# Moving the ternary weight quantization of a transformer layer from the feed-forward stage into the attention stages

## What was changed

A class `Feeder` quantizes the same 192 tiles in the same eight VectorE operations, one tile at each call of `step`. It is called after each of the 64 chunks of the K projection, after each of the 32 chunks of the V projection, and six times in each of the 16 heads of the attention. A tile goes through a load (GpSimd's queue), the eight operations, a DMA transpose (ScalarE's queue for even tiles, SyncE's for odd ones) and a store of the transposed tile (SyncE's queue) to `wgqt` or `wptdram`. The feeder has two tile buffers `qb`, and transposes into `qquot` for even and `qm2` for odd tiles; these two are also the temporaries of the eight operations. The feed-forward block no longer quantizes: in both halves it loads transposed tiles from `wgqt` with plain DMAs on GpSimd's queue. The additions of the bias after the Q and K matmuls move from VectorE to ScalarE. The order of the feed-forward matmuls stays as it was.

```diff
+    qb = [at("qb%d" % i, [128, D], BF16, o=KA0 + i * D * 2) for i in range(2)]
+    qquot = at("qquot", [128, D], BF16, o=KA0 + 2 * D * 2)
+    qm2 = at("qm2", [128, D], BF16, o=KA0 + 3 * D * 2)
+    qpt = [qquot, qm2]
...
-            return e.tensor_scalar(Qbig[:, cc * TQ:(cc + 1) * TQ],
-                                   PS[:, par * 1024: par * 1024 + TQ],
-                                   bq_t[:, cc:cc + 1], None, AL.add)
-        te = P.op("dve", evq, deps=[tq, t_bq])
+            return e.activation(Qbig[:, cc * TQ:(cc + 1) * TQ],
+                                PS[:, par * 1024: par * 1024 + TQ],
+                                AF.Identity, bias=bq_t[:, cc:cc + 1])
+        te = P.op("act", evq, deps=[tq, t_bq])
...
+    class Feeder:
+
+        N_GU = 2 * FFH // 128
+        N_WP = DB * (FFH // D)
+
+        def __init__(self):
+            self.n = self.N_GU + self.N_WP
+            self.i = 0
+            self.load_tok = {}
+            self.buf_free = [[qbig_done], [qbig_done2]]
+            self.chain = [qbig_done]
+            self.qpt_st = [qbig_done, qbig_done2]
+            self.last = {}
+
+        def _load(self, i):
+            par = i % 2
+            if i < self.N_GU:
+                srcap = wgu_d[i * 128:(i + 1) * 128, :]
+            else:
+                t, sub = (i - self.N_GU) // (FFH // D), (i - self.N_GU) % (FFH // D)
+                srcap = wp_d[t * 128:(t + 1) * 128, sub * D:(sub + 1) * D]
+            self.load_tok[i] = P.dma(
+                "pool", "dga%d" % par,
+                (lambda e, srcap=srcap, par=par:
+                 e.dma_start(out=qb[par][:, :], in_=srcap)),
+                deps=self.buf_free[par])
+            self.last["dga%d" % par] = self.load_tok[i]
+
+        def step(self, k=1):
+            for _ in range(k):
+                if self.i >= self.n:
+                    return
+                i = self.i
+                self.i += 1
+                for j in (i, i + 1):
+                    if j < self.n and j not in self.load_tok:
+                        self._load(j)
+                par = i % 2
+                ip = i % 2
+                b = qb[par]
+                ng = D // 64
+                t1 = P.op("dve", (lambda e, b=b: e.tensor_reduce(
+                    qgs[:, 0:ng],
+                    b[:, :].rearrange("p (g s) -> p g s", s=64),
+                    AX.X, AL.add, apply_absolute_value=True)),
+                    deps=[self.load_tok[i]] + self.chain)
+                t2 = P.op("dve", (lambda e: e.tensor_scalar(
+                    qgc[:, 0:ng], qgs[:, 0:ng], 1.0 / 64, None, AL.mult)),
+                    deps=[t1])
+                t3 = P.op("dve", (lambda e: e.tensor_scalar(
+                    qgs[:, 0:ng], qgc[:, 0:ng], 1e-8, None, AL.max)),
+                    deps=[t2])
+                t4 = P.op("dve", (lambda e: e.reciprocal(
+                    qgr[:, 0:ng], qgs[:, 0:ng])), deps=[t3])
+                t5 = P.op("dve", (lambda e, b=b: e.tensor_tensor(
+                    qquot[:, :].rearrange("p (g s) -> p g s", s=64),
+                    b[:, :].rearrange("p (g s) -> p g s", s=64),
+                    qgr[:, 0:ng].unsqueeze(2).broadcast_to([128, ng, 64]),
+                    AL.mult)), deps=[t4, self.qpt_st[0]])
+                t6 = P.op("dve", (lambda e: e.tensor_scalar(
+                    qm2[:, :], qquot[:, :], -0.5, None, AL.is_lt)),
+                    deps=[t5, self.qpt_st[1]])
+                t7 = P.op("dve", (lambda e: e.scalar_tensor_tensor(
+                    qm2[:, :], qquot[:, :], 0.5, qm2[:, :],
+                    AL.is_gt, AL.subtract)), deps=[t6])
+                t8 = P.op("dve", (lambda e, b=b: e.tensor_tensor(
+                    b[:, :].rearrange("p (g s) -> p g s", s=64),
+                    qm2[:, :].rearrange("p (g s) -> p g s", s=64),
+                    qgs[:, 0:ng].unsqueeze(2).broadcast_to([128, ng, 64]),
+                    AL.mult)), deps=[t7])
+                self.chain = [t8]
+                tq_eng, tq_sem = (("act", "dqt0") if ip == 0
+                                  else ("sync", "dqt1"))
+                tp = P.dma(tq_eng, tq_sem,
+                           (lambda e, b=b, ip=ip: e.dma_start(
+                               out=qpt[ip][:, :].rearrange(
+                                   "p (k r) -> p k r", k=DB),
+                               in_=b[:, :], transpose=True)),
+                           deps=[t8, self.qpt_st[ip]])
+                self.last[tq_sem] = tp
+                self.buf_free[par] = [tp]
+                if i < self.N_GU:
+                    def stg(e, i=i, ip=ip):
+                        return e.dma_start(
+                            out=wgqt[i * 128:(i + 1) * 128, :],
+                            in_=qpt[ip][:, :])
+                    ts_ = P.dma("sync", "dqs%d" % ip, stg, deps=[tp])
+                else:
+                    t, sub = (i - self.N_GU) // (FFH // D), (i - self.N_GU) % (FFH // D)
+                    def stw(e, t=t, sub=sub, ip=ip):
+                        dst = wptdram[sub * D:(sub + 1) * D,
+                                      t * 128:(t + 1) * 128]
+                        dst = dst.rearrange("(k p) r -> p k r", p=128)
+                        return e.dma_start(
+                            out=dst, in_=qpt[ip][:, :].rearrange(
+                                "p (k r) -> p k r", k=DB))
+                    ts_ = P.dma("sync", "dqs%d" % ip, stw, deps=[tp])
+                self.qpt_st[ip] = ts_
+                self.last["dqs%d" % ip] = ts_
+
+        def finish(self):
+            while self.i < self.n:
+                self.step(1)
+            return [t for t in self.last.values()] + self.chain
+
+    feeder = Feeder()
...
-                return e.tensor_scalar(kvst[par][:, 0:SW],
-                                       PS[:, par * 512:par * 512 + SW],
-                                       bk_t[:, h:h + 1], None, AL.add)
-            te = P.op("dve", evk, deps=[tk, t_bk, kst_par[par]])
+                return e.activation(kvst[par][:, 0:SW],
+                                    PS[:, par * 512:par * 512 + SW],
+                                    AF.Identity, bias=bk_t[:, h:h + 1])
+            te = P.op("act", evk, deps=[tk, t_bk, kst_par[par]])
             kev_par[par] = te
...
             k_stores.append(ts_)
+            feeder.step(1)
...
             v_stores.append(ts_)
+            feeder.step(1)
...
             d_last = tav
+            if gsb % 2 == 0 and gsb <= 12:
+                feeder.step(1)
...
+    feeder_done = feeder.finish()
...
-        te = P.op("dve", eva, deps=[to, ac_par[par]] + bvbo_done)
+        te = P.op("dve", eva, deps=[to, ac_par[par]] + bvbo_done +
+                  (feeder_done if rc < 2 else []))
...
-    def quant_tile(dst_bf, deps):
-        ng = D // 64
...
-            if sh == 0:
-                bg, bu = wnat[par * 2], wnat[par * 2 + 1]
-                tg = P.dma("pool", "dg%d" % (par * 2),
-                           (lambda e, j=j, bg=bg: e.dma_start(
-                               out=bg[:, :],
-                               in_=wgu_d[j * 128:(j + 1) * 128, :])),
-                           deps=wnat_free[par * 2])
...
-                qg = quant_tile(bg, [tg] + qchain)
-                qu = quant_tile(bu, [tu, qg])
-                qchain = [qu]
-                tpg = P.dma("act", "dt%d" % (par * 2),
-                            (lambda e, bg=bg, par=par: e.dma_start(
-                                out=wT[par * 2][:, :].rearrange(
-                                    "p (k r) -> p k r", k=DB),
-                                in_=bg[:, :], transpose=True)),
...
-            else:
-                sg_, su_ = wgq_stores[j]
-                tpg = P.dma("act", "dt%d" % (par * 2),
-                            (lambda e, j=j, par=par: e.dma_start(
-                                out=wT[par * 2][:, :].rearrange(
-                                    "p (k r) -> p k r", k=DB),
-                                in_=wgqdram[j * 128:(j + 1) * 128, :],
-                                transpose=True)),
...
+            tpg = P.dma("pool", "dg%d" % (par * 2),
+                        (lambda e, j=j, par=par: e.dma_start(
+                            out=wT[par * 2][:, :],
+                            in_=wgqt[j * 128:(j + 1) * 128, :])),
+                        deps=wT_free[par * 2] +
+                        (feeder_done if sh == 0 and j < 2 else []))
+            tpu = P.dma("pool", "dg%d" % (par * 2 + 1),
+                        (lambda e, j=j, par=par: e.dma_start(
+                            out=wT[par * 2 + 1][:, :],
+                            in_=wgqt[FFH + j * 128:
+                                     FFH + (j + 1) * 128, :])),
+                        deps=wT_free[par * 2 + 1] +
+                        (feeder_done if sh == 0 and j < 2 else []))
...
-        if sh == 0:
-            wpt_free = [None, None]
-            for t in range(DB):
```

(94 more changed lines are left out.)

## The program it belongs to

```python
xn = layernorm(x)                                   # x: 4 x 2048 x 2048
q, k, v = xn @ Wq + bq, xn @ Wk + bk, xn @ Wv + bv  # 16 heads of 128
attn = softmax(q k^T / sqrt(128) + causal) v @ Wo + bo

def ternary_quant(w):                               # groups of 64, in bf16
    scale = clip(mean(abs(w_g)), 1e-8)
    return clip(round(w_g / scale), -1, 1) * scale

gate, up = split(xn @ ternary_quant(w_gate_up).T)   # 16384 x 2048
h = rms_norm(silu(gate) * up)
out = x + attn + h @ ternary_quant(w_proj).T        # 2048 x 8192
```

## The kernel as it stood

| | before |
|---|---|
| time, 2 runs | 7084.63 us median (7080.06 to 7089.2) |
| the profiled execution: time, span of its slowest core | 7088.93 us, 7087.4 us |
| TensorE busy (matmul) | 2976.0 us, 42% of the span |
| VectorE busy | 2598.2 us, 37% |
| ScalarE busy | 439.8 us, 6% |
| bandwidth of the DMA queues | 91 GB/s, mean over the span |

### Profiler output for the unedited kernel

How to read it: one execution, slowest core, us unless ns; L and a number is a source line. 1 busy time by engine, 2 the same in 40 slices (tenths; PEclk the granted TensorE clock), 3 DMA queues, 4 the chain that set the end, 5 groups by cost and what they waited for, 6 DMA issues and landing times.

```text
span 7087.4 us, 33155 instructions; the slowest of 8 cores (7026.4 to 7087.4 us)
## 1 busy us (share of the span) xinstructions
PE 2976.0 (42%) x11224; PEld 1118.7 (16%) x11224; DVE 2598.2 (37%) x2135; ACT 439.8 (6%) x480; POOL 142.5 (2%) x268
## 2 busy tenths in 40 slices
PE   0269688775522222222222222000065555556666
PEld 0124332221201010101000010000022222222222
DVE  5212111211355556565555555999900000000000
ACT  2000014442000000000000000000000000000000
POOL 0000000000000000000000000000000000000000
PEclk9989898887756565666656565555598877876789
DMA  5531310003343333334343433777755433332355
GB/s 155 107 57 38 72 54 24 30 24 60 83 86 74 80 80 80 80 77 83 75 84 72 86 74 72 139 136 139 131 196 193 128 65 60 63 61 61 95 191 183
DMA packets 997020, 646.17 MB, mean 91 GB/s; under 512 B 894323, under 2 KB 902644, under 8 KB 989684
## 3 DMA queue, kind: packets, MB, share of 16 engines
q10 hardware_dynamic: 752384, 314.63, 18.1%
q0 software_dynamic: 38016, 142.62, 12.5%
q1 hardware_dynamic: 206454, 186.80, 9.0%
HBM read 463.60 MB, written 134.22 MB: 84 GB/s over the span
## 4 chain that ended last, share of the span: by engine, by line
PE 38%; DVE 34%; DMA 20%; issue 4%; ACT 2%; ACTq 2%; DVEq 1%; POOL 0%; SPq 0%; POOLq 0%
PE PS L724 9%; PE PS L729 8%; DMA wpT<-wptdram 6%; DVE quot L612 6%; DVE m2b L619 6%; DVE wnat L622 6%; DVE gsum L601 6%; DMA wT<-wnat 5%; DMA wT<-wgqdram 5%; PE PS L841 4%; PE PS L349 3%; PE PS L393 3%; DVE m2b L617 2%; PE PS L505 2%; PE PS L500 2%
## 5 line engine op out<-in xcount | busy, mean ns | idle before, releaser
L724 PE MATMUL PS<-XT_own,wT 128*128 128x512 bf16 x2048 | 952.8, 465 | 2133.1 <-DMA wT<-wnat 1794.2
L729 PE MATMUL PS<-XT_own,wT 128*128 128x512 bf16 x2048 | 942.6, 460 | 0.0
L841 PE MATMUL PS<-wpT,Hbig 128*128 128x512 bf16 x2048 | 508.2, 395 | 1022.9 <-DMA wpT<-wptdram 988.3
L744 DVE TENSOR_TENSOR Hbig<-silu_sb,PS 128x512 bf16<-128x512 bf16 x128 | 88.0, 687 | 2019.9 <-ACT silu_sb L740 2019.9
L724 PEld LDWEIGHTS PS<-XT_own,wT 128*128 128x128 bf16 x2048 | 236.4, 115 | 2518.5 <-issue 2378.4
L619 DVE SCALAR_TENSOR_TENSOR m2b<-quot,m2b 128x2048 bf16<-128x2048 bf16 x192 | 440.1, 2292 | 20.7 <-DVE m2b L617 0.9
L622 DVE TENSOR_TENSOR wnat<-m2b,gsum 128x2048 bf16<-128x2048 bf16 x192 | 440.1, 2292 | 20.6 <-DVE m2b L619 0.9
L612 DVE TENSOR_TENSOR quot<-wnat,grc 128x2048 bf16<-128x2048 bf16 x192 | 440.1, 2292 | 20.4 <-DVE grc L610 0.5
L601 DVE TENSOR_REDUCE gsum<-wnat 128x32 f32<-128x2048 bf16 x192 | 438.3, 2283 | 23.3 <-DMA wnat<-wgu 10.2
L841 PEld LDWEIGHTS PS<-wpT,Hbig 128*128 128x128 bf16 x2048 | 189.9, 100 | 1340.8 <-issue 1171.5
L870 DVE SCALAR_TENSOR_TENSOR ost<-PS,invcol,acct 128x2048 f32<-128x2048 f32 x8 | 18.8, 2350 | 795.7 <-PE PS L841 761.5
(11 more groups left out here) (68 smaller groups left out, 1965.6 us busy)
## 6 DMA issues: line engine op xcount, KB each, us to landing
wpT<-wptdram ACTq DMA_DIRECT2D x256, 512.0 KB, 3.2
wnat<-wgu POOLq DMA_DIRECT2D x128, 512.0 KB, 5.2
wgqdram<-wnat SPq DMA_DIRECT2D x128, 512.0 KB, 3.5
wnat<-wp POOLq DMA_DIRECT2D x64, 512.0 KB, 8.5
wptdram<-wpt SPq DMA_DIRECT2D x64, 512.0 KB, 4.7
Xf<-x_kv SPq DMA_DIRECT2D x16, 1024.0 KB, 5.3
Xf<-x_q SPq DMA_DIRECT2D x8, 1024.0 KB, 5.3
Wsb<-Wq POOLq DMA_DIRECT2D x16, 512.0 KB, 6.6
```

The costliest lines, as they stand in the source:

```text
L724: e.matmul(PS[:, (gb + rh) * 512:(gb + rh) * 512 + w], wT[par * 2][:, k * 128:(k + 1) * 128], XT_own[:, k * TQ + scol0 + rh * 512: k * TQ ...
L729: ii = e.matmul(PS[:, (2 + rh) * 512:(2 + rh) * 512 + w], wT[par * 2 + 1][:, k * 128:(k + 1) * 128], XT_own[:, k * TQ + scol0 + rh * 512: ...
L841: ii = e.matmul(PS[:, sc * 2048 + dt * 512: sc * 2048 + (dt + 1) * 512], Hbig[:, k * SHALF + row * 128: k * SHALF + row * 128 + 128], wpT[ ...
```

## Forecast, written ahead of the run

The prediction took the feeder's loop of transpose, store and VectorE operations to bound K projection to attention. Output projection ending near 4030 us, 1280 for pairs, 860 for projection halves and small gaps gave 6230 us, 8 in 10 between 5950 and 6750.

## On the chip

New time over old: 0.8174, so faster.

The kernel after the change takes 5819.17 us (median of 13 runs), the kernel before in the same measurement 7195.99 us (median of 10); the ratio is 0.8174 with a 95% interval of 0.8138 to 0.8210. In some executions of either kernel the cores of one die are granted a lower TensorE clock and take longer; the two medians include them and the ratio leaves them out. The profiled execution of the kernel after took 5819.17 us, against 7088.93 us of the profiled one before.

What follows compares the result with a forecast made beforehand.

Steps and rivals of the forecast that it cites:

- The second cause: Feed-forward pairs: each pair of 32 matmuls takes 7 us and about 3 for silu and product, its loads hidden.
- The stage set by the feeder: K projection to attention: becomes as long as the feeder, whose pace isn't VectorE's work alone, about 11 us a tile.
- each tile also waits for a transpose (5.4 us) and a store (3.5 us): Feeder: the transposed tile lies in a temporary of the next quantization; two tiles take 2 x 8.9 + 8 + 5.6.
- one tile: Feeder: two tiles with handoffs take about 33 us, 16.5 a tile; 192 tiles make 3170 us.
- end of the feeder: After the attention: the feeder ends near 480 + 3360 = 3840 us.
- Wo and output projection: After the feeder's end near 3840 us: the output projection ends near 4030 us.
- 128 pairs: Feed-forward block, both halves: 1280 us for 128 pairs, at 0.218 us a matmul.
- two halves of projection loops: Feed-forward block: the two projection halves take 860 us.
- the wait for Wv and the ends of the heads: Feeder: the load of Wv and each head's end, where VectorE's queue stands, add some 190 us.
- the upper side: Feeder: blocked queues, transposes and stores make a tile take 22 us or more; about 7400 us; slower by over 2% 0.08.

## Looking back

### Why the direction was right and the size was too small

The forecast was 6230 us, between 5950 and 6750. The kernel took 5819 us: faster, as forecast, and by more than the range allowed.

**The main cause.** The kernel became faster because the quantization of the 192 weight tiles, which stood in turns with the matmuls of the first feed-forward half, now runs in the time of the projections and the attention. That stage grew by 1806 us, to 3179 us, and the first half shrank by 2623 us, to 680 us. With the same feeder run after the attention instead of beside it, the kernel took 6778.69 us, so 960 us of the gain hang on the overlap (912 to 1010 core by core; some of it is that run's lower clock in the projections). Moved without overlap, the quantization would have gained nothing in these stages: in that run the feeder and the first half's pairs took 2676 + 685 = 3361 us, one after the other, and the stage that they replace took 3303. The feeder's pace is hardly worse beside the K projection, 13.75 us a tile, than with TensorE idle, 13.4 for the same tiles.

**The second cause, also foreseen in kind.** The tiles of a pair are now loaded while the pair before is multiplied, since GpSimd's queue does not stand behind the silu. The second half's pairs went from 16.8 us (1077 us for 64) to 10.5 (675 us). With these loads on ScalarE's queue a pair took 14.7 us (14.2 on a core with a higher clock) and the kernel 6383.42 us. So about 4 of the 6 us a pair come from the early issue; the other 2 came with the plain load in place of the DMA transpose, which no run tested by itself. Nor does a run show what the move of the bias additions to ScalarE did. The amounts of the two causes are each measured with the other part in place; they need not add up to the 1270 us.

**The stage set by the feeder: right.** The prediction said that the stages from K projection to attention become as long as the feeder, and that VectorE's 11 us are not the pace, because the transposed tile lies in a temporary of the next quantization. Both were so. With a buffer of its own for the transposed tile the pace in the K projection fell from 13.75 to 11.55 us a tile, the feeder ended 435 us earlier and the kernel took 5545.75 us.

**The step that failed: "each tile also waits for a transpose (5.4 us) and a store (3.5 us)".** The structure of the sum, by which two tiles take two transposes, two stores and seven operations of VectorE in turn, was right, and these two numbers were not. They came from the kernel before, in which each gate and up tile was stored and transposed at the same moment. In the kernel after, the store follows the transpose, and the two took 3.8 and 2.8 us. So two tiles take 27.1 us and not 33: the transposes 7.6 and not 10.8, the stores 5.5 and not 7.0, the operations with their hand-overs 14.0 and not 15.2. With such a store put back beside the transpose, the transpose took 5.3 us on ScalarE's queue and 4.6 on SyncE's, the pace rose to 15.1 us a tile and the kernel took 6007.93 us, 189 us longer; the forecast had missed by 411. The list of DMA issues of the kernel before had a transpose nearer to the new situation, that of the projection tiles, whose own store came later:

```profile
wT<-wnat ACTq DMA_TRANSPOSE x128, 5.4
...
wpt<-wnat ACTq DMA_TRANSPOSE x64, 3.8
```

The first of these two was taken; with the second the sum would have been 192 x 1.6 = 307 us shorter, 5923 us, still above the 5819 measured.

| term | forecast, us | measured, us |
|---|---|---|
| one tile | 16.5 | 13.6 |
| end of the feeder | 3840 | 3470 |
| Wo and output projection | 190 | 184 |
| 128 pairs | 1280 | 680 + 675 = 1355 |
| two halves of projection loops | 860 | 401 + 408 = 809 |
| total, with 60 us of gaps in the forecast | 6230 | 5819 |

The miss is the first line, 192 x 2.9 = 557 us, less about 180 that were given back. The feeder's operations ran from 486 to 3466 us, 2980 us, which is 369 more than 192 x 13.6; the forecast had added only 190, for the wait for Wv and the ends of the heads. In VectorE's timeline of the kernel after, the last operations of tiles 63, 64 and 191:

```profile
1362.80 2.29 DVE L403 TENSOR_TENSOR qb<-qm,qgs 128x2048 bf16<-128x2048 bf16 x1
...
1439.87 2.29 DVE L403 TENSOR_TENSOR qb<-qm,qgs 128x2048 bf16<-128x2048 bf16 x1
...
3463.70 2.29 DVE L403 TENSOR_TENSOR qb<-qm,qgs 128x2048 bf16<-128x2048 bf16 x1
```

The wait for Wv lies between the first two, 77 us in place of 14: some 63 us. At the ends of 15 heads a tile took 24.1 us in place of 12.6 or 14.0: some 160 us. So these two cost about 220 us, near the 190 set for them. Another 100 us or so, which the forecast had not, are the 64 projection tiles: their store took 3.8 and not 2.8 us, and away from the ends of the heads they took 15.2 us each. The rest is small.

In the feed-forward block, where rows of the same matmuls were at hand, the two terms miss by +75 and -51 us. That these two nearly cancel, and that 180 of the 557 us came back through a cost that the forecast had not named, is luck.

**The range.** It reached from 5950 to 6750 us: wide above the estimate, where blocked queues might have cost more, and narrow below. The same term carried all of the 3170 us, 192 times over; 2.9 us on it moves the end by more than 500. The fear behind the upper side, that the blocked queues of ScalarE and SyncE hold the feeder up, did not come true: ScalarE stood 796 us behind the transposes in the K projection, and TensorE waited 559 us for it, but the feeder, which sets the length of this stage, waited for neither.

### What to carry to other kernels

When work is moved beside other work, find the longest loop of waits in the moved part (here transpose, store, division) and count it by the number of tiles; the time per turn, times the turns, is the forecast, and a buffer that cuts the loop is worth the difference to the busiest engine. Take each duration from a row in which the same transfers run beside each other as will run then: here the same transpose took 3.8 us, and 5.3 us with a store of its tile beside it. And look at which queue a load is issued from: a load behind an instruction that waits for the matmuls can't run beside them.

### What the runs showed of the hardware that was not expected

- A plain store that reads the same tile lengthened a DMA transpose from 3.8 to 5.3 us (4.6 with both on SyncE's queue), and was itself longer, 3.4 us against 2.8 us of a store that runs after the transpose. (The Trainium skill, "DMA: Bandwidth & Descriptors", section "Rules for kernel authors", says that a transpose next to ordinary DMAs needs nothing; nothing here contradicts that as a rule on correct data, but in time it cost 1.5 us a tile.) Such a store is not the only thing that goes with a long transpose: in the V projection of the kernel after, some odd tiles' transposes on SyncE's queue took 5.3 to 6.3 us, such as one that started at 1513.45 us, 11 us after the last store before it was issued. Why stays open.

```profile
1513.45 5.41 DMA qm<-qb
```

- The granted clock of TensorE followed the gaps between the pairs. The second half of the kernel before, 16.8 us a pair with its loads in the gaps, was granted 0.74; the pairs of the kernel after, 10.6 us, were granted 0.92; in the 2620 us without a matmul it was 0.50, which is the lower level, 1.2 of 2.4 GHz. The second half's 64 pairs kept TensorE busy for 612 us before and 518 us after, so roughly 100 of the 402 us that they gained went with the higher clock. (The Trainium skill, "TensorE: Matmul & The Clock Gate", section "What's actually happening", says that the throttled state is the default and activity releases it; these stretches agree.)
- The pace of the feeder changed by only some 0.3 us with the matmuls and the K stores beside it (13.75 us a tile, and 13.4 for the same tiles without them). A tile's load took 6.5 us there and 6.1 us alone, but VectorE waited for a load over 2 us only twice, before the first tile (243.9 us) and once at the start of the attention (3.2 us): the load is not in the loop.
